# Storing the first two output blocks from GpSimd's queue instead of SyncE's

### What does this kernel compute?

```python
def fake_quant(x, scale, zp):
    q = jnp.clip(jnp.round(x / scale + zp), 0.0, 255.0)
    return (q - zp) * scale

def ffn(x):
    gate_w = gate_t.astype(jnp.float32) * gate_s[:, None]     # (3584, 1024), ternary int32
    up_w = up_t.astype(jnp.float32) * up_s[:, None]
    down_w = down_t.astype(jnp.float32) * down_s[:, None]     # (1024, 3584)
    return (silu(x @ gate_w.T) * (x @ up_w.T)) @ down_w.T

x = x + jnp.tanh(g_xattn[0]) * (fake_quant(layernorm(x)) @ fake_quant(ctx_4096))
x = x + jnp.tanh(g_ffn[0]) * ffn(layernorm(x))
```

### Which lines change?

The two stores leave SyncE's program and are issued by GpSimd, which waits for each block as SyncE did. They signal a semaphore of their own, on which GpSimd waits at its end. GpSimd's program has no other work behind its reduction of the scales. SyncE keeps the loads and the store of the last block.

```diff
+        blocks_out = sem("blocks_out")
...
                 sp.dma_start(stage[:, slot, 0:piece_words(p)], piece_source(p)).then_inc(piece_in[p], 16)
-            for b, (first, width, _) in enumerate(DOWN_BLOCKS[:-1]):
-                sp.wait_ge(out_ready, b + 1)
-                sp.dma_start(out[:, first:first + width], x1[:, first:first + width]).then_inc(out_done, 16)
             sp.wait_ge(last_out_ready, 1)
             sp.dma_start(out_turned, outT[:, :]).then_inc(out_done, 16)
-            sp.wait_ge(out_done, 16 * len(DOWN_BLOCKS))
+            sp.wait_ge(out_done, 16)
...
             nc.gpsimd.partition_all_reduce(max_out[:, :], max_in, P, RMAX).then_inc(scale_max, 1)
+
+            for b, (first, width, _) in enumerate(DOWN_BLOCKS[:-1]):
+                pool.wait_ge(out_ready, b + 1)
+                pool.dma_start(out[:, first:first + width], x1[:, first:first + width]).then_inc(blocks_out, 16)
+            pool.wait_ge(blocks_out, 16 * (len(DOWN_BLOCKS) - 1))
```

### What did one profiled run look like?

How to read it: one execution, slowest core, us unless ns; L and a number is a source line. 1 busy time by engine, 2 the same in 40 slices (tenths; PEclk the granted TensorE clock), 3 DMA queues, 4 the chain that set the end, 5 groups by cost and what they waited for, 6 DMA issues and landing times.

```text
span 154.3 us, 1995 instructions; the slowest of 8 cores (152.8 to 154.3 us)
## 1 busy us (share of the span) xinstructions
PE 94.1 (61%) x673; PEld 62.5 (40%) x673; DVE 89.8 (58%) x210; ACT 79.6 (52%) x118; POOL 4.5 (3%) x10
## 2 busy tenths in 40 slices
PE   0000698037999996566448655756476647676674
PEld 0000343035788884454336434544322112233253
DVE  0776898989489967447375365553654231243253
ACT  3077995556068766355454455535545243325453
POOL 1001008000000000000000000000000000000000
PEclk9999999955699999999999999999999999999999
DMA  5999999999999999999999999999999999999982
GB/s 171 260 278 308 341 327 331 319 357 350 312 359 357 297 342 348 329 338 350 342 357 333 342 346 338 329 321 350 319 314 310 342 357 332 350 329 331 331 285 82
DMA packets 8795, 49.44 MB, mean 320 GB/s; under 512 B 977, under 2 KB 1873, under 8 KB 3794
## 3 DMA queue, kind: packets, MB, share of 16 engines
q1 hardware_dynamic: 8786, 49.32, 96.1%
HBM read 48.80 MB, written 0.52 MB: 320 GB/s over the span
## 4 chain that ended last, share of the span: by engine, by line
DMA 58%; PE 20%; issue 10%; ACT 5%; DVE 5%; POOL 1%; POOLq 0%; DVEq 0%
DMA stage<-in_down 41%; DMA stage<-in_gate_up 17%; PE ps L293 11%; PE ps L263 6%; ACT w L340 3%; PE ps L315 2%; PE ps L273 1%; DVE x_row L573 1%; DVE stats L422 1%; ACT a_q L355 1%; ACT aT L360 1%; PE ps L252 1%; DVE gate L479 0%; ACT y_parts L376 0%; DVE y L580 0%
## 5 line engine op out<-in xcount | busy, mean ns | idle before, releaser
L293 PE MATMUL ps<-xT,w 128*128 128x256 f16 x448 | 54.5, 281 | 20.8 <-ACT w L340 19.9
L340 ACT CAST w<-stage 128x1024 f16<-128x1024 int32 (+5 forms) x53 | 45.7, 866 | 41.2 <-DMA stage<-in_down 21.8
L468 DVE CAST w<-stage 128x1024 f16<-128x1024 int32 (+5 forms) x53 | 30.7, 581 | 50.0 <-DMA stage<-in_down 25.2
L293 PEld LDWEIGHTS ps<-xT,w 128*128 128x128 f16 x448 | 43.7, 101 | 31.5 <-ACT w L340 13.1
L315 PE MATMUL ps<-w,hid 128*128 128x512 f16 (+1 forms) x112 | 23.8, 354 | 13.0 <-DVE w L468 11.8
L315 PEld LDWEIGHTS ps<-w,hid 128*128 128x128 f16 x112 | 9.7, 97 | 27.0 <-DVE w L468 18.1
L395 ACT ACTIVATE silu<-gate,gs_eff 128x128 f32<-128x128 f32 x28 | 9.7, 394 | 16.8 <-DVE gate L479 16.8
L323 ACT ACTIVATE stage<-stage,x_row,der 128x1024 f32<-128x1024 f32 x8 | 9.5, 1232 | 4.4 <-DMA stage<-in_ctx 4.4
L479 DVE TENSOR_REDUCE up<-ps 128x256 f32<-128x512 f32 x14 | 9.6, 685 | 2.6 <-PE ps L293 2.2
L252 PE MATMUL ps<-ident,a_q 128*128 128x128 f16 x8 | 1.0, 308 | 15.7 <-ACT a_q L355 15.7
L479 DVE TENSOR_REDUCE gate<-ps 128x256 f32<-128x512 f32 x14 | 9.5, 680 | 0.0
(11 more groups left out here) (69 smaller groups left out, 41.1 us busy)
## 6 DMA issues: line engine op xcount, KB each, us to landing
stage<-in_gate_up SPq DMA_DIRECT2D x28, 1024.0 KB, 24.1
stage<-in_down SPq DMA_DIRECT2D x7, 1024.0 KB, 27.4
stage<-in_ctx SPq DMA_DIRECT2D x4, 1024.0 KB, 12.6
stage<-in_down SPq DMA_DIRECT2D x5, 768.0 KB, 24.6
stage<-in_down SPq DMA_DIRECT2D x4, 384.0 KB, 18.0
stage<-in_down SPq DMA_DIRECT2D x4, 256.0 KB, 10.1
x_row<-in_x SPq DMA_DIRECT2D x1, 543.5 KB, 4.0
stage<-in_down SPq DMA_DIRECT2D x2, 192.0 KB, 10.2
```

Source lines behind the costliest of these rows:

```text
L293: mm = pe.matmul(ps[:, bank + a, j * 2 * P:(j + 1) * 2 * P], weights[:, a, k, :], xT[:, k, :, :].rearrange("p m c -> p (m c)"), start=(k = ...
L340: nc.scalar.copy(w16[:, ring_slot(p), mine], stage[:, (p + CTX_SLOTS) % STAGE, mine]).then_inc(act_cast, 1)
L468: V.tensor_copy(w16[:, ring_slot(p), mine], stage[:, (p + CTX_SLOTS) % STAGE, mine]).then_inc(dve_cast, 1)
```

### How long did it take before?

| | |
|---|---|
| time, median of 3 runs | 155.82 us (155.76 to 156.5) |
| time of the profiled execution | 155.66 us |
| its span on the slowest core | 154.3 us |
| busy: TensorE, VectorE, ScalarE, GpSimd | 94.1, 89.8, 79.6, 4.5 us |
| read from HBM, written to it | 48.80 MB, 0.52 MB |
| chain of waits: DMA, TensorE, issue | 58%, 20%, 10% of the span |
| from issue to landing, store of the first block (256 KB) | 4.1 us |
| from issue to landing, store of the second block (192 KB) | 3.2 us |
| from issue to landing, store of the last block (64 KB) | 1.5 us |

### What happened to the run time?

The kernel now needs 0.51% more time.

The changed kernel takes 156.94 us (median of 8 runs, 156.58 to 157.4) beside 156.06 us for the kernel before (8 runs, 155.76 to 156.5): 0.88 us more, a ratio of 1.0051 with a 95% interval of 1.0032 to 1.0070 (the ratio is estimated from the single runs; the quotient of the two medians is 1.0056). The profiled execution took 156.58 us with a span of 155.1 us on its slowest core, core 3 (before: 155.66 and 154.3 us, core 6).

A forecast was written before the change was run, and what follows sets the result against it. The prediction took the kernel to be bound by its loads where the change acts. To 155.82 us it added 0.77 us for the first store's bytes delaying later loads, giving 156.59 us; it forecast 156.6 us, range 155.7 to 157.4 us.

The forecast's parts named there:

- Loads bound the kernel where the change acts: From 137 to 141 us: DMA engines busy 0.97 at 341 GB/s, chain waiting 11.16 us on down-weight loads up to 148.80 us.
- The place of the bytes costs, not the queue: First block's store: 256 KB move some 9 us forward, ahead of loads on which the end hangs; same bytes, different place.
- The size of that term, 262144 bytes at 341 GB/s = 0.77 us: First store among the loads: its bytes take 0.77 us, and loads still to come are late by about that much.
- The forecast of 156.6 us and the side of the 0.5%: Whole kernel: 156.6 us, slower, only just at the 0.5% bound; slower by over 0.5% had chance 0.45.
- The second store, moved to GpSimd too, costs nothing: Second block, ready at 149.55 us: its store needs 3.2 us, lands before the last store, about 1.5 us to spare.
- Nothing comes back at the end, as the last store stays where it was: Kernel end: last store stays with SyncE, issued at 152.73 us, landing in 1.5 us, still ends the kernel; no gain.
- The rival, slack behind 149.8 us that swallows the delay: Before 150.6 us: engines' slack (0.60 us) takes up most of the delay, about 155.9 us; within 0.5% had chance 0.43.

### Why was the prediction right, and where it was off?

**Main cause.** The change makes the kernel slower, by 0.88 us (156.94 beside 156.06 us), because the first block's 256 KB are written some 9 us earlier, in a stretch in which the DMA engines are already full with loads for which the end waits. With the same GpSimd store held back until the sixth-last load had landed, the kernel took 155.44 us beside 155.75 us before (ratio 0.9971, 95% interval 0.9954 to 0.9988); with it issued as soon as the block was finished, 156.74 us beside 155.65 us (1.0080, 1.0049 to 1.0111). In both, the second store was with SyncE.

**Loads bound the kernel where the change acts: right.** The prediction read this from a DMA share of 0.97 between 137 and 141 us and a chain of waits that rests on loads. After the change the share is 0.98 in that stretch, and the chain rests on loads until 150.70 us where it left them at 148.80 us.

**The place of the bytes costs, not the queue: right in the main.** The prediction gave the queue itself no term. With SyncE's own queue carrying the store ahead of its last six loads, and GpSimd storing nothing, the kernel took 156.64 us beside 155.65 us (1.0071, 1.0045 to 1.0098). The Trainium skill, page "DMA: Bandwidth & Descriptors", section "Issuing engines are not separate DMA queues", says that transfers started by sync or gpsimd run on the same 16 DMA engines and interleave, and that another issuing engine saves only the issue time. The runs agree in the time of the kernel: 0.99 us were lost with SyncE's early store and 1.09 us with GpSimd's.

**The size of that term, 262144 bytes at 341 GB/s = 0.77 us: too small.** The device time rose by 0.88 us, but the stretch from the first block's addition to the last block's final operation, in which the bytes do their harm, rose by 1.03 us (14.88 to 15.91 us, medians over the cores). The spread over the cores is wide (14.11 to 15.20 and 15.60 to 16.33 us), so this pair alone hardly tells 1.03 from 0.77; with the first store made three times the same stretch took 18.01 us, 1.05 us for each further 256 KB. So the step that failed is the price of a byte: the prediction took the mean rate of the loads, and the cost was a third more.

Where the surplus comes from is open. In the last 3 us ahead of the second block's addition the DMA engines moved 322 GB/s before the change, 302.5 GB/s after it and 223 GB/s with three stores (medians over the cores). With three stores they were in part idle there, at a DMA share of 0.85. With one store they were not, the share being over 0.98 before and after, and a kernel that lost nothing, with GpSimd's store held back until the sixth-last load had landed, shows 308.5 GB/s, so the fall to 302.5 GB/s proves little. For a single early store the surplus is hardly resolved either: the stretch grew by 0.67 us with SyncE's and by 1.02 us with GpSimd's first store alone, by 0.87 us in either on the cores at full clock.

**The forecast of 156.6 us and the side of the 0.5%.** The prediction started from 155.82 us, the median of three runs of the kernel before; eight runs have 156.06 us. Of the 0.35 us by which the forecast was low, 0.24 us lie there and 0.11 us in the price of the bytes. That the ratio came out at 1.0051, on the side of more than 0.5%, was luck: its interval, 1.0032 to 1.0070, reaches to both sides.

**The second store, moved to GpSimd too, costs nothing: right.** With the second store back on SyncE's queue and only the first on GpSimd's, the stretch took 15.90 us, no different from the change as a whole. The second store lands in 2.4 us, about 0.6 us ahead of the last store's issue (150.49 + 2.4 = 152.9, against 153.50 us).

**Nothing comes back at the end, as the last store stays where it was: right.** It takes 1.5 us from issue to landing before and 1.6 us after, so the change won nothing there.

**The rival, slack behind 149.8 us that swallows the delay: not seen.** The prediction's way to no loss was that the last pieces land faster than TensorE uses them. Before the change TensorE came free for one of the last pieces at 150.29 us (149.78 + 0.51), and VectorE's half of that piece's cast was over at 150.24 us (149.95 + 0.29), so there was only 0.05 us to spare. After the change this cast started 0.78 us later and the next ones 0.83 us later, each behind a wait for a load. From the second block's addition to the last operation the medians over the cores are 3.41 us before and 3.66 us after: nothing was made up. There is room at the end, but for stores and not for late loads: a store issued there by GpSimd, even at the moment of the last load's issue, cost nothing (155.72 us beside 155.75 us, ratio 0.9989, 0.9968 to 1.0010).

### What carries over to other kernels?

While loads keep the DMA engines full and the end waits for those loads, a store that isn't urgent belongs behind them, whichever engine issues it; moved to an idle engine's queue, as here, it can overtake loads that are already waiting. Price such a move by the bytes put ahead of the last load, with a margin over the mean rate (here 1.03 to 1.05 us for each 256 KB from GpSimd's queue and not 0.77 us). A store can also be too late: held until the last load had landed, GpSimd's store itself ended the kernel, at 157.00 us.

### What did the runs show of the hardware that was not expected?

**A store on a queue of its own overtook loads, one on the same queue didn't.** In the kernel after, GpSimd's store started at 138.16 us and landed in 7.1 us, at about 145.3 us. The last of the 384 KB loads had been issued at 131.56 us, 6.6 us ahead of the store; it needed 15.4 us to land and was cast at 146.99 us. With the first store put among SyncE's loads instead, ahead of the last six, it landed in 9.6 us and left the pieces issued ahead of it nearly unmoved: the second block's addition came 11.58 us behind the first one, beside 11.34 us in the kernel before. The Trainium skill, page "DMA: Bandwidth & Descriptors", section "Queues, rings and completion order", says that a DMA engine takes turns between the queues that have work, packet by packet; the order of landing agrees with that.

**The start of a store by GpSimd took 0.3 us in some kernels and 0.6 us in others.** In the kernel after, 0.31 us passed from the end of VectorE's addition to the start of the store instruction (137.85 to 138.16 us). Where GpSimd waited for the block and then for the last load, it was 0.6 us from that load's landing (151.25 to 151.86 us). Where it waited for the block and then for the two casts ahead of the last load's issue, it was also 0.60 us, from the end of ScalarE's cast (146.94 to 147.54 us). So the release by a DMA isn't what makes it slow; whether the further waits do was not tried. The instruction then took 0.87 us, the second one of a trace 0.55 us.

**A clock dip near the end.** In the profiled execution with the first store alone moved to GpSimd, TensorE on core 4 had stood idle for 1.78 us before 149.59 us, while a load was awaited, and had then worked for over a microsecond at full clock. Then its granted clock fell. Busy time by stretch:

```profile
core 4: us, PE busy (x) PEld busy (x) DVE busy (x) ACT busy (x) POOL busy (x), PEclk, DMA share, GB/s
149.00:151.00 2.00, 1.27 (x17) 0.93 (x18) 1.72 (x6) 1.26 (x4) 0.00 (x0) 1.00 0.21 77
151.00:153.00 2.00, 2.00 (x22) 2.00 (x21) 1.12 (x5) 1.48 (x5) 0.00 (x0) 0.52 0.31 113
```

And the chain of waits of the same execution:

```profile
150.86 3.67 PE ps L321 x34
```

A clock of 0.52 is close to the lower of the two levels, 1.2 GHz. The last 34 matmuls took 3.67 us where in the kernel before they took 2.50 us (0.51 + 0.62 + 1.37). This execution, at 157.98 us, is the longest of its kernel's six; the median is 156.74 us with it and 156.63 us without it. With the first store made three times, six of the eight cores showed such a dip, to 0.50 to 0.78 in the last 3 us ahead of the second block's addition.
